# Pair products of a 40-field recommendation tower: plain float32, an even and an odd field in TensorE's two row halves, in place of fp32r high and low parts stacked over all 128 rows

### Which function is being tuned?

```python
e = jnp.stack([tbl_0[ids[:, 0]], ..., tbl_39[ids[:, 39]]], axis=1)      # 512 x 40 x 64
p, q = e[:, rowidx], e[:, colidx]                                       # 780 pairs i < j
z = jnp.einsum('bie,fie,bif->bi', p, param, q)                          # param 64 x 780 x 64
h = jnp.concatenate([z, dense_ctx], axis=1)                             # 512 x 796
h = jnp.maximum(h @ W_top1 + b_top1, 0.0)                               # 796 x 512
h = jnp.maximum(h @ W_top2 + b_top2, 0.0)                               # 512 x 256
y = h @ W_top3                                                          # 256 x 1
```

### What does the change do?

- A tile is now one field against a couple of partners, with float32 weights of 64 rows x 128 columns. The two tiles of a slot are of an even and an odd field; one lies in rows 0 to 63 and the other in rows 64 to 127, each with its own PSUM bank. Each is a single float32 matmul.
- High and low parts of weights and fields, their rings, copies and doubled fields are gone; weight chunks go from HBM straight to the matmul's operand.
- Fields come in 20 couples. A couple is gathered (eight indirect DMAs, ring of 8 couples), transposed with four 128x128 transposes and copied once by ScalarE. The one-hot look-up of three tables is gone, so all 40 fields are gathered: 160 indirect DMAs in place of 148.
- The number of slots (200), VectorE's multiply, the quads and the MLP stay. Quads come in twos from the start. The high and low parts of the first MLP layer stay.

The diff's core (the removed lines are mostly left out):

```diff
+COUPLES = FIELDS // 2
+SLOTS = []
+for _c in range(1, COUPLES):
+    SLOTS += [(_c, _c, m, m) for m in range(_c)]
+    if _c % 2:
+        SLOTS.append((_c - 1, _c, _c - 1, _c))
+NS = len(SLOTS)
+NT = 2 * NS
 QUADS = NT // 4
-CHUNK = 16
-CHUNKS = NT // CHUNK
+LAST_COUPLE = [max(s[:2]) for s in SLOTS]
+CHUNK = 8
+CHUNKS = NS // CHUNK
...
+def tile(t):
+    s = SLOTS[t // 2]
+    return 2 * s[t % 2] + t % 2, s[2 + t % 2]
...
-Z_BANK, E_BANKS = 6, (7, 4)
+Z_BANK, E_BANK = 6, 7
+U_SLOTS = 3
+WEIGHT_RING, G_RING, PROD_RING = 6, 8, 8
+SESSION, BEHIND = 2, 2
+LEAD = 4
+W1_AT = 100
...
+    steps = [("T", 0), ("T", 1)]
+    couples, quads = 2, 0
+    for s in range(NS):
+        if s == W1_AT:
+            steps += [("W", c) for c in range(W1_CHUNKS)]
+        lead = 1 if couples < 15 else LEAD
+        while couples < COUPLES and s + lead < NS and LAST_COUPLE[s + lead] >= couples:
+            steps.append(("T", couples))
+            couples += 1
+        steps.append(("M", s))
+        while quads + SESSION <= QUADS and s >= 2 * (quads + SESSION) - 1 + BEHIND:
+            steps += [("S", q) for q in range(quads, quads + SESSION)]
+            quads += SESSION
+    return steps + [("S", q) for q in range(quads, QUADS)]
...
         @block.gpsimd
...
+            for c in range(COUPLES):
+                if c >= G_RING:
+                    pool.wait_ge(transposed, c - G_RING + 1)
+                for k in (2 * c, 2 * c + 1):
                     for bt in range(BT):
                         pool.indirect_dma_start(
+                            out=gathered[:, c % G_RING, bt, k % 2, :], out_offset=None, in_=tables[k],
+                            in_offset=bass.IndirectOffsetOnAxis(ap=ids_sb[:, bt, k:k + 1], axis=0))\
+                            .then_inc(couple_in[c % G_RING], 16)
+            for c in range(W1_CHUNKS):
+                pool.wait_ge(w1_hi_done, c + 1)
+                nc.gpsimd.tensor_tensor(w1_lo[:, c, :], w1_raw[:, c, :], w1_hi[:, c, :].bitcast(f32), ALU.subtract)\
+                  .then_inc(w1_lo_done, 1)
...
         @block.scalar
...
+                if what == "T":
                     act.wait_ge(transposed, n + 1)
+                    nc.scalar.copy(e_pairs[:, n, :], psum[:, E_BANK, :]).then_inc(e_done, 1)
                 elif what == "W":
+                    act.wait_ge(w1_in, 16)
+                    nc.scalar.copy(w1_hi[:, n, :], w1_raw[:, n, :]).then_inc(w1_hi_done, 1)
...
         @block.vector
...
+                if what == "M":
                     dve.wait_ge(u_done, n + 1)
+                    dve.wait_ge(e_done, LAST_COUPLE[n] + 1)
                     if n >= PROD_RING:
                         dve.wait_ge(reduced, (n - PROD_RING) // 2 + 1)
+                    a, b = SLOTS[n][2:]
+                    if a == b:
+                        e = e_pairs[:, a:a + 1, :].to_broadcast([P, 2, BATCH])
                     else:
+                        e = e_pairs[:, a:b + 1, :]
                     u = slot_bank(n)
                     nc.vector.tensor_tensor(prod[:, n % PROD_RING, :, :], psum[:, u:u + 2, :], e, ALU.mult)\
                       .then_inc(prod_done, 1)
...
+            def transpose_couple(c):
+                if c == 0:
+                    pe.wait_ge(ident_in, 16)
                 else:
+                    pe.wait_ge(e_done, c)
+                pe.wait_ge(couple_in[c % G_RING], 16 * 2 * BT * (c // G_RING + 1))
+                for bt in range(BT):
+                    last = nc.tensor.transpose(psum[:, E_BANK, P * bt:P * (bt + 1)],
+                                               gathered[:, c % G_RING, bt, :, :].rearrange("p o e -> p (o e)"),
+                                               ident_sb[:])
+                last.then_inc(transposed, 1)
             def multiply_slot(s):
-                    weights = stack[:, c % STACK_RING, t % 2, P * u:P * (u + 1)]
-                    nc.tensor.matmul(bank, weights, e_hi[:, k % K_RING, :], start=True, stop=False)
-                    last = nc.tensor.matmul(bank, weights, e_lo[:, k % K_RING, :], start=False, stop=True)
+                c, at = s // CHUNK, P * (s % CHUNK)
+                if s % CHUNK == 0:
+                    pe.wait_ge(weights_in[c % WEIGHT_RING], 16 * (c // WEIGHT_RING + 1))
+                pe.wait_ge(e_done, LAST_COUPLE[s] + 1)
+                if s >= U_SLOTS:
+                    pe.wait_ge(prod_done, s - U_SLOTS + 1)
+                for o in range(2):
+                    rows = slice(EMB * o, EMB * (o + 1))
+                    last = nc.tensor.matmul(psum[:, slot_bank(s) + o, :], weights[rows, c % WEIGHT_RING, at:at + P],
+                                            e_pairs[rows, SLOTS[s][o], :], start=True, stop=True)
                 last.then_inc(u_done, 1)
...
+    weights = np.zeros((P, NT, 2, EMB), param.dtype)
     rows = np.full(ZB * P, PAIRS + DENSE)
     for t in range(NT):
+        k, m = tile(t)
         for h in range(2):
+            j = 2 * m + h
+            if j // 2 == k // 2 and j == k:
+                continue
+            a, b = min(j, k), max(j, k)
+            part = slice(EMB * (k % 2), EMB * (k % 2 + 1))
+            weights[part, t, h, :] = (param if j < k else swapped)[:, pair_index(a, b), :]
+            rows[z_row(t, h)] = pair_index(a, b)
+    halves = weights.reshape(2, EMB, NS, 2, P)
+    chunks = np.concatenate([halves[0, :, :, 0], halves[1, :, :, 1]])
+    chunks = chunks.reshape(P, CHUNKS, CHUNK * P).transpose(1, 0, 2)
```

More of the change, by code:

```diff
@@ L103 @@
-Z_BANK, E_BANKS = 6, (7, 4)
-EARLY_SLOTS, EARLY_FIELDS = 8, 9
-def slot_bank(s):
[L108 to L145, removed]
-def schedule():
[L155 to L197, removed]
@@ L213, in build @@
+def build(nc, tables, ids, chunks, w1, ident, sel, dense_sel, dense, b1, w2, b2, w3, out):
     f32, f32r, i32 = mybir.dt.float32, mybir.dt.float32r, mybir.dt.int32
@@ L231, in build @@
         dense_sb = sb("dense_sb", [DENSE, BATCH])
[L232 to L240, removed]
-        prod = sb("prod", [P, PROD_RING, 2, BATCH])
-        table_parts = [sb(f"table_parts{i}", [VR, VT, 2 * EMB], f32r) for i in range(2)]
-        z_parts = sb("z_parts", [P, 2 * ZB, BATCH], f32r)
-        z_hi, z_lo = z_parts[:, 0:ZB, :], z_parts[:, ZB:2 * ZB, :]
+        gathered = sb("gathered", [P, G_RING, BT, 2, EMB])
+        e_pairs = sb("e_pairs", [P, COUPLES, BATCH])
+        weights = sb("weights", [P, WEIGHT_RING, CHUNK * P])
+        prod = sb("prod", [P, PROD_RING, 2, BATCH])
+        w1_raw = sb("w1_raw", [P, W1_CHUNKS, 2 * H1])
+        w1_hi = sb("w1_hi", [P, W1_CHUNKS, 2 * H1], f32r)
+        w1_lo = sb("w1_lo", [P, W1_CHUNKS, 2 * H1], f32r)
+        z_hi = sb("z_hi", [P, ZB, BATCH], f32r)
+        z_lo = sb("z_lo", [P, ZB, BATCH], f32r)
         w2_sb = sb("w2_sb", [P, H1 // P, H2])
@@ L250, in build @@
         h1_sb, h2_sb, y_sb = e_pairs[:, 0:4, :], e_pairs[:, 4:6, :], e_pairs[:, 6, 0:BT]
-        onehot = z_parts[0:VR, :, :]
-        ids_all = [e_pairs[0:VR, 16 + i, :].bitcast(i32) for i in range(2)]
-        table_raw = [e_pairs[0:VR, 18 + i, :].rearrange("p (c x) -> p c x", x=EMB) for i in range(2)]
         psum = ctx.enter_context(nc.psum_tensor("psum", [P, 8, BATCH], f32))
         MLP_LOADS = 6
[L259 to L279, removed]
+        ids_in, ident_in, sel_in, w1_in, mlp_in = (sem(f"{n}_in") for n in ("ids", "ident", "sel", "w1", "mlp"))
+        weights_in = [sem(f"weights_in{i}") for i in range(WEIGHT_RING)]
+        couple_in = [sem(f"couple_in{i}") for i in range(G_RING)]
+        transposed, e_done = sem("transposed"), sem("e_done")
+        u_done, prod_done, reduced = sem("u_done"), sem("prod_done"), sem("reduced")
+        w1_hi_done, w1_lo_done = sem("w1_hi_done"), sem("w1_lo_done")
         z_hi_done, z_lo_done = sem("z_hi_done"), sem("z_lo_done")
@@ L284, in build @@
         block = ctx.enter_context(nc.Block())
[L286 to L300, removed]
-        def moved_out(eng, c):
-            if c >= LO_RING:
-                b = c - LO_RING
-                eng.wait_ge(lo_in[b % STACK_RING], 32 * (b // STACK_RING + 1))
         def block_ends(q):
             return (q + 1) % Z_WINDOWS == 0 or q == QUADS - 1
-        def parts_ready(eng, k):
-            if is_small(k):
-                eng.wait_ge(parts_done, smalls(k))
-            elif coupled(k):
-                eng.wait_ge(lo_doubled, k + 1 - COUPLES)
-            else:
-                eng.wait_ge(e_lo_done, gathers(k))
-        def pairs_ready(eng, k):
-            for n, done in ((smalls(k), small_pair_done), (gathers(k), e_pair_done)):
-                if n:
-                    eng.wait_ge(done, n)
-        def place_free(eng, k):
-            if k >= K_RING:
-                eng.wait_ge(u_done, slots_of_field(k - K_RING))
-                if is_small(k - K_RING):
-                    eng.wait_ge(small_pair_done, smalls(k - K_RING))
-        def field_bank_read(eng, k):
-            if is_small(k):
-                parts_ready(eng, k)
-            else:
```

(213 more changed lines are left out.)

60 lines of the change are left out of this document (3 added, 57 removed).

### What did one profiled run look like?

The page is one execution under the profiler, slowest core; times in us unless marked ns, Lnnn a source line. Parts: engine busy times, 40 slices in busy tenths (PEclk is TensorE's granted clock), DMA queues, the critical chain, the costliest instruction groups (busy, mean ns, idle before and its releaser), DMA issues.

```text
span 375.1 us, 5160 instructions
## 1 busy us (share of the span) xinstructions
PE 344.7 (92%) x1846; PEld 204.6 (55%) x1846; DVE 281.2 (75%) x281; ACT 168.1 (45%) x228; POOL 205.3 (55%) x177
## 2 busy tenths in 40 slices
PE   0445899999899999999999999999999999999997
PEld 0333545555455656566565665656556565564874
DVE  1565898878699798888897978979789788885010
ACT  1259986654554475528271814618227124010010
POOL 5788777878778887878885633832203105220000
PEclk9966999999999999999999999999999999999999
DMA  5551942151551665454656240480802501000000
GB/s 134 194 138 41 277 101 74 26 133 28 133 131 27 147 181 133 116 148 98 167 141 170 69 126 13 129 203 24 225 0 64 162 0 58 0 2 0 0 2 0
DMA packets 15077, 35.79 MB, mean 95 GB/s; under 512 B 4622, under 2 KB 4878, under 8 KB 15052
## 3 DMA queue, kind: packets, MB, share of 16 engines
q1 hardware_dynamic: 10316, 30.60, 30.1%
q0 software_dynamic: 4736, 4.86, 5.8%
HBM read 22.34 MB, written 0.00 MB: 60 GB/s over the span
## 4 chain that ended last, share of the span: by engine, by line
PE 70%; POOL 11%; DMA 6%; issue 5%; ACT 4%; DVE 2%; SPq 0%; DVEq 0%; POOLq 0%; ACTq 0%
PE psum L626 22%; PE psum L641 20%; PE psum L627 19%; POOL gathered L412 10%; DMA e_pairs<-in_tbl 5%; PE psum L675 2%; PE psum L667 2%; PE psum L668 2%; PE psum L669 2%; PE psum L597 1%; POOL lo L423 1%; DMA gathered<-in_tbl,ids_sb 1%; DVE prod L563 1%; DVE z_parts L525 1%; ACT e_hi L474 1%
## 5 line engine op out<-in xcount | busy, mean ns | idle before, releaser
L563 DVE TENSOR_TENSOR prod<-psum,e_pairs 128x1024 f32<-128x1024 f32 x200 | 232.3, 1217 | 31.4 <-PE psum L627 30.8
L412 POOL DMA_INDIRECT gathered<-in_tbl,ids_sb x148 | 145.0, 980 | 59.6 <-issue 40.8
L626 PE MATMUL psum<-e_hi,stack 128*128 128x512 f32 x400 | 165.4, 414 | 3.7 <-issue 3.6
L627 PE MATMUL psum<-e_lo,stack 128*128 128x512 f32 x400 | 157.6, 394 | 0.0
L626 PEld LDWEIGHTS psum<-e_hi,stack 128*128 128x128 f32 x400 | 75.5, 189 | 60.0 <-issue 32.9
L641 PE MATMUL psum<-prod,sel_sb 128*32 128x512 f32 x800 | 98.9, 600 | 1.0 <-DVE prod L563 1.0
L627 PEld LDWEIGHTS psum<-e_lo,stack 128*128 128x128 f32 x400 | 75.8, 189 | 13.9
L423 POOL TENSOR_TENSOR lo<-raw,hi 128x1024 fp32r<-128x1024 f32 x21 | 50.5, 2407 | 37.1 <-ACT hi L438 36.8
L474 ACT CAST e_hi<-psum 64x512 fp32r<-64x512 f32 x22 | 12.8, 581 | 91.8 <-PE psum L597 91.5
L444 ACT CAST stack<-raw 64x1024 fp32r<-64x1024 f32 x50 | 52.2, 1047 | 0.7
L641 PEld LDWEIGHTS psum<-prod,sel_sb 128*32 128x32 f32 x800 | 19.6, 109 | 47.2 <-issue 31.3
(11 more groups left out here) (37 smaller groups left out, 158.2 us busy)
## 6 DMA issues: line engine op xcount, KB each, us to landing
raw<-in_chunks SPq DMA_DIRECT2D x29, 512.0 KB, 5.6
stack<-lo SPq DMA_DIRECT2D x50, 256.0 KB, 4.0
gathered<-in_tbl,ids_sb POOLq DMA_INDIRECT x148, 3.7
e_pairs<-in_ids_row SPq DMA_DIRECT2D x3, 250.0 KB
e_pairs<-in_tbl SPq DMA_DIRECT2D x3, 250.0 KB
w_sb<-in_w SPq DMA_DIRECT2D x1, 512.0 KB
ids_sb<-in_idx SPq DMA_DIRECT2D x1, 80.0 KB, 2.0
ident_sb<-in_ident SPq DMA_DIRECT2D x1, 64.0 KB, 13.2
```

The source lines that it names most:

```text
L412: pool.indirect_dma_start(out=gathered[:, n % G_RING // 2, bt, n % 2, :], out_offset=None, in_=tables[ORDER[n]], in_offset=bass.IndirectOf ...
L563: nc.vector.tensor_tensor(prod[:, n % PROD_RING, :, :], psum[:, u:u + 2, :], e, ALU.mult)\
L626: nc.tensor.matmul(bank, weights, e_hi[:, k % K_RING, :], start=True, stop=False)
L627: last = nc.tensor.matmul(bank, weights, e_lo[:, k % K_RING, :], start=False, stop=True)
```

### What were the times without the change?

| | before |
|---|---|
| time, median of 3 | 377.06 us |
| span of the profiled execution | 375.1 us |
| TensorE matmul busy | 344.7 us (92%) |
| weight loads busy | 204.6 us (55%) |
| VectorE busy | 281.2 us (75%) |
| ScalarE busy | 168.1 us (45%) |
| GpSimd busy | 205.3 us (55%) |
| chain that ended last | PE 70%, POOL 11%, DMA 6%, issue 5% |
| gather, issue to landing (median) | 3.7 us |

### What did the forecast say?

TensorE was taken to bound the kernel from about 50 us on, waiting for fields before that. Couple 7 at 93 us plus 243 us of slots gave 336; 336 + 34 + 2 = 372, taken as 371 us, range 360 to 390.

### What happened to the run time?

Run time stayed within half a per cent, up by 0.34%.

The changed kernel takes 378.30 us (median of 12 runs, 377.04 to 379.35); the kernel before took 377.1 us beside it (12 runs). The ratio is 1.0034, with a 95% interval of 1.0022 to 1.0045: a little slower, 1.3 us. The forecast was 371 us, range 360 to 390.

What follows compares the result with a forecast made beforehand.

Steps and rivals of the forecast that it cites:

- float32 in two row halves costs what the split arithmetic cost: TensorE slots: two float32 matmuls side by side take about 0.9 us, against 0.99 us before; 10 to 20 us gained overall.
- the work of the other engines was off the path: Work taken from ScalarE, GpSimd and DMA was off the path; VectorE, at 1.2 us a slot, stays just below TensorE.
- the first 90 us go by gathers: At the start, gathers come every 1.37 us, eight per couple, about 11 us; three former one-hot fields queue there too.
- couple 7 ready at 93 us: At the start, couple 7 is complete after 64 gathers: 3 + 64 x 1.35 + 3.7 = 93 us.
- the dropped copies of weights as a help to the gathers: At the start, gathers may come a little faster without the weight copies; 371 us taken instead of 372.
- 176 slots of 1.38 us after couple 7: TensorE's slots from couple 7 on, each with its share of quads: 243 us, ending near 336 us instead of 341.
- 34 (tail): After the last slot, the old kernel's tail of 34 us (341 to 375) stays.
- 2 (timed run above the span): The whole kernel's timed run is 2 us above the profiled span.
- less 1 for faster gathers: Start: 371 us taken in place of 372, as gathers may come a little faster.
- Faster was given 0.60: Whole kernel: chance 0.60 of being faster, 0.10 of being within 0.5% and 0.30 of being slower.

### Why was the forecast wrong, and where the gain went?

**The main cause.** The change is worth nothing because what it wins in arithmetic it gives back in the start. It drops the one-hot look-up of three small tables, so that twelve more gathers stand ahead on GpSimd's queue. The old kernel with that look-up taken out, and nothing else changed, took 388.4 us in place of 376.8, 11.7 us more. The changed kernel took 378.3 us, so the rest of the change wins 10.1 us (2.7% of the old kernel's time, by the ratios 1.0305 and 1.0034 to it). In that rest a loss of 4.5 us is hidden, which comes from loads issued at a bad time and is told below; with them issued later the changed kernel took 373.8 us, 14.7 us less than the old one with all fields gathered.

The traces show the same two terms. By the sixteenth of the 200 slots the changed kernel is 12.4 us behind the old one, and the 184 slots after it take 12.1 us less (1.436 us each in place of 1.502). That leaves 0.3 us. The profiled spans differ by 1.4 us, and the other 1.1 us lie behind the issue of the final store (2.9 us to the end of the span in place of 1.8); why is open.

**Right: float32 in two row halves costs what the split arithmetic cost.** The forecast had 0.9 us a slot, from 0.875 us for a full float32 matmul, and a gain of 10 to 20 us on TensorE in all. Four slots in a row took 3.63 us. With both tiles in the same half, which leaves the odd fields' own data out, they took 7.06 us and the kernel 539.2 us, so the halves do run side by side. Over the 184 slots TensorE was busy for 264.2 us in place of 274.3, and for 274.2 in the old kernel with all fields gathered: the new arithmetic with its schedule is worth 10 us.

**Right within 2 us: the work of the other engines was off the path.** ScalarE lost 145 us of work, VectorE 42 and GpSimd 45. TensorE had been idle for 2.0 us in the old kernel's 184 slots and was not idle at all in the new one's, so no more than that came of it once the start was over.

**Right in kind, mis-sized: the first 90 us go by gathers.** The forecast had a gather each 1.35 us, couple 7 ready at 93 us and TensorE held by the gathers until then. GpSimd issued a gather every 1.25 us without a stall (2.96 to 61.78 for 47 steps):

```profile
2.96 1.09 POOL L164 DMA_INDIRECT gathered<-in_tbl,ids_sb  x1 [2.51 <-DMA ids_sb<-in_idx]
...
61.78 0.94 POOL L164 DMA_INDIRECT gathered<-in_tbl,ids_sb  x1 [0.30 <-issue]
```

The pace forecast was too slow by 0.1 us a gather. TensorE was last held by couple 5, at 67.95 us, and not by couple 7. By the forecast's own figures couple 5 would have set an end near 331 us (71.5 + 188 x 1.38), and couple 7 one of 336. TensorE transposed couple 7 at 88.38 us, behind the backlog that couple 5 had left, 4.6 us sooner than forecast. With the late loads out of the way it was 84.81 us, 8.2 us sooner, so the delay not foreseen hid nearly half of the error in the pace. That the start rules the time was right: with four couples brought by plain DMAs, which leaves out the look-up of their eight fields, the kernel took 340.3 us, 38 us less, and slots 20 to 199 took the same 256.8 us.

**Not seen: a burst of loads on couple 5.** The change issues 2 MB of first-layer weights and the MLP's 0.5 MB after the eighth slot, from 56.6 us on, just when couple 5 is gathered; the old kernel brought the first-layer weights as its last four weight chunks, from 266.8 us on. Couple 5's last rows took 6.2 us to reach TensorE. With those loads issued at 133 us they took 2.5 us, and the kernel 373.8 us in place of 378.3: 0.8% faster than the old one, and 2.8 us above the forecast. The forecast counted the dropped copies of weights as a help to the gathers and did not ask when the remaining loads are issued. The Trainium skill's page "DMA: Bandwidth & Descriptors", section "SWDGE vs HWDGE vs iDMA", says that GpSimd's gathers and the plain DMAs run on the same engines and take turns there; the run agrees in that the gathers were slower beside the loads, and does not show the turns themselves.

**The step that failed: 176 slots of 1.38 us after couple 7.** The forecast multiplied the slots left behind couple 7 by 1.38 us and had 243 us. From couple 7's transposes at 88.38 us to the last two quads at 341.66 us it was 253.3 us, and the same 253.3 us with the late loads moved (84.81 to 338.09). The 1.38 us were a slot (0.9 us) and its share of quads (0.46 us). They left out the transposes of the couples, which stand on TensorE too: couples 7 to 19, 13 times 0.58 us, 7.5 us. The slots themselves took (253.3 - 7.5)/177 = 1.389 us; one slot more than counted and 0.009 us a slot make up the other 3 us. Next to transposes and quads a slot takes 0.96 us and not 0.91.

**The sum.** Forecast: 93 + 243 + 34 (tail) + 2 (timed run above the span), less 1 for faster gathers, 371 us. Measured: 88.4 + 253.3 + 34.8 + 1.8 = 378.3 us. The slots' term alone is 10.3 us too small, the start 4.6 us too large. The two together, 5.7 us at the last slots, moved the forecast from a gain of 1.6% to none. Faster was given 0.60 on a gain of 6 us out of a sum of 371, with terms that turned out 5 and 10 us off; that was too sure.

What stays open: how TensorE's 10.1 us divide between the slots' matmuls (0.96 us a slot against 0.99 in the same place), fewer transposes and fewer changes between the kinds of work. No run took these apart.

### What carries over to other kernels?

When a change takes work off every engine and replaces part of the input path as well, run the old arithmetic with the new input path first: here that alone cost 11.7 us and hid a gain of 10. In a stage where TensorE waits for small gathers, most of a delay goes into the end: twelve more gathers, 15 us of issuing at 1.25 us each, cost 11.7 us, and a bulk load that held a couple up by 3.8 us cost 3.6 us at the last slot. Move bulk loads to where TensorE has a backlog. When TensorE is the full engine, sum everything that stands on it for a stage, transposes included, before a forecast of one per cent is made.

### What did the runs show of the hardware?

- Two float32 matmuls of 64 rows x 128 columns and 512 moving columns, in the two row halves and in two PSUM banks, take 0.91 us together and 1.77 us in the same half (3.63 and 7.06 us for four such pairs in a row).
- TensorE's granted clock was near the lower of its two levels (1.2 of 2.4 GHz) behind several waits of the start. Three slots in a row took 4.63 us after 5.33 us idle, 5.03 us after 3.67 us idle and 4.80 us after 7.13 us idle, at a mean granted clock of 0.61, 0.53 and 0.57; after 1.53 us idle they took 2.85 us at a clock of 1.00. With the idle stretch shortened from 7.13 to 3.67 us the clock was low all the same, so only the earlier arrival was won.
- A gather issued in a stretch in which the DMA engines were 89% busy, mostly with plain DMAs, reached TensorE 6.2 us after its issue, and in a quiet stretch (11% busy) 2.5 us after it; the pace of issue on GpSimd, 1.25 us, did not change.
